# Local attention: the transposes of both token pairs between the sixth and the seventh projection

### What does this kernel compute?

```python
q = (hidden_states @ Wq).reshape(bsz, q_len, NUM_HEADS, HEAD_DIM).transpose(0, 2, 1, 3)
k = (hidden_states @ Wk).reshape(bsz, q_len, NUM_HEADS, HEAD_DIM).transpose(0, 2, 1, 3)
v = (hidden_states @ Wv).reshape(bsz, q_len, NUM_HEADS, HEAD_DIM).transpose(0, 2, 1, 3)
scores = jnp.einsum('bhqd,bhkd->bhqk', q, k) * SCALING + mask
attn = jax.nn.softmax(scores.astype(jnp.float32), axis=-1).astype(q.dtype)
out = jnp.einsum('bhqk,bhkd->bhqd', attn, v)
out = out.transpose(0, 2, 1, 3).reshape(bsz, q_len, NUM_HEADS * HEAD_DIM)
return out @ Wo
```

### What does the change do?

Both calls of `turn` stand after the sixth projection (`hh == 5`). Before, the turn of pair 0 stood after the fifth. Nothing else differs, on TensorE or on another engine.

```diff
                 for hh in range(HS):
                     next_projection(hh)
-                    if hh == HS - 4:
+                    if hh == HS - 3:
                         turn(s, 0)
-                    if hh == HS - 3:
                         turn(s, 1)
                     if hh >= HS - 2:
                         mix(s, unit, hh - HS + 2, first and half == 0)
```

### What did one profiled run look like?

One profiled execution on the slowest core, in us unless ns is written; L12 is line 12 of the kernel. 1 busy time (PEld: TensorE's weight loads), 2 busy tenths in 40 slices (PEclk: granted clock), 3 DMA queues, 4 the chain that ended last, 5 costly groups with the idle time before them and its releaser, 6 DMA issues. The chain is left out here.

```text
span 1588.6 us, 38014 instructions
## 1 busy us (share of the span) xinstructions
PE 1484.8 (93%) x14948; PEld 1397.0 (88%) x14948; DVE 929.3 (58%) x1715; ACT 795.0 (50%) x1388; POOL 351.2 (22%) x401
## 2 busy tenths in 40 slices
PE   7999999999999999999999998789999999786784
PEld 6999999999999999999999997679999999634463
DVE  4555555555555555555555556168889888653116
ACT  4565465465455455455456555155556666421214
POOL 1110110110110110110110110044444444342442
PEclk9999999999999999999999999699999999997997
DMA  6101101101101101101001001612112221300646
GB/s 215 51 1 34 33 0 33 33 0 33 33 0 33 32 1 33 27 6 33 23 10 33 14 13 40 177 38 58 48 50 59 59 59 50 109 14 17 159 92 215
DMA packets 89983, 78.25 MB, mean 49 GB/s; under 512 B 17184, under 2 KB 88400, under 8 KB 89936
## 3 DMA queue, kind: packets, MB, share of 16 engines
q1 hardware_dynamic: 86864, 73.39, 16.2%
q0 software_dynamic: 3072, 4.20, 1.6%
HBM read 58.56 MB, written 19.01 MB: 49 GB/s over the span
## 5 line engine op out<-in xcount | busy, mean ns | idle before, releaser
L614 DVE TENSOR_TENSOR a_mix_lo<-a_ps_mix,a_mix_hi 128x512 fp32r<-128x512 f32 x256 | 174.1, 690 | 221.7 <-ACT a_mix_hi L493 221.5
L418 PE MATMUL a_ps_qk<-a_xT_hi,a_wqk_hi 128*128 128x256 f32 x1024 | 298.3, 291 | 2.4 <-POOL a_xT_lo L288 2.3
L418 PE MATMUL a_ps_qk<-a_xT_hi,a_wqk_lo 128*128 128x256 f32 x1024 | 290.0, 283 | 0.0
L418 PE MATMUL a_ps_qk<-a_xT_lo,a_wqk_hi 128*128 128x256 f32 x1024 | 289.7, 283 | 0.0
L374 PE MATMUL a_ps_out<-a_wvo,a_mix_lo 128*128 128x256 f32 x1024 | 285.4, 279 | 0.0
L372 PE MATMUL a_ps_out<-a_wvo,a_mix_hi 128*128 128x256 f32 x1024 | 285.3, 279 | 0.0
L373 PE MATMUL a_ps_out<-a_wvo,a_mix_hi 128*128 128x256 f32 x1024 | 285.0, 278 | 0.0
L465 ACT ACTIVATE carried<-a_ps_qk 128x512 f32<-128x512 f32 x256 | 152.6, 596 | 257.6 <-PE a_ps_qk L418 255.7
L493 ACT ACTIVATE a_mix_hi<-a_ps_mix 128x512 fp32r<-128x512 f32 x256 | 148.5, 593 | 174.0 <-PE a_ps_mix L358 173.2
L418 PEld LDWEIGHTS a_ps_qk<-a_xT_hi,a_wqk_hi 128*128 128x128 f32 x1024 | 196.1, 191 | 5.0 <-issue 2.7
L418 PEld LDWEIGHTS a_ps_qk<-a_xT_lo,a_wqk_hi 128*128 128x128 f32 x1024 | 196.3, 192 | 0.0
(11 more groups left out here) (251 smaller groups left out, 3151.8 us busy)
## 6 DMA issues: line engine op xcount, KB each, us to landing
carried<-x SPq DMA_DIRECT2D x32, 256.0 KB, 4.3
a_xT_raw<-xT SPq DMA_DIRECT2D x16, 256.0 KB, 3.9
a_y_and_res<-x SPq DMA_DIRECT2D x16, 256.0 KB, 2.8
x<-a_y_and_res SPq DMA_DIRECT2D x16, 256.0 KB, 2.2
l_x_nat<-x SPq DMA_DIRECT2D x16, 256.0 KB, 2.9
l_x_res<-x SPq DMA_DIRECT2D x16, 256.0 KB, 3.0
x<-rows SPq DMA_DIRECT2D x16, 256.0 KB, 2.3
summed<-rows SPq DMA_DIRECT2D x16, 256.0 KB, 2.6
```

The lines of the kernel that those rows point to most:

```text
L418: last = pe.matmul(dst, w, v[:, c, :], start=(n == 0), stop=(n == 3 * KC - 1))
L614: dve.tensor_tensor(lo, src, hi, ALU.subtract).then_inc(mix_lo_done, 1)
```

### How long did it take before?

| | before |
|---|---|
| median of 3 runs, us | 1596.93 (1595.39 to 1597.7) |
| the profiled execution, us | 1590.36 |
| its span, us | 1588.6 |
| TensorE matmul busy, us | 1484.8 (93%) |
| VectorE busy, us | 929.3 (58%) |
| ScalarE busy, us | 795.0 (50%) |
| granted TensorE clock, mean | 0.966 |

### What was predicted before the run?

TensorE was taken to bound the local attention; 1.4 us later at the third mix, less about 0.2 us back at the fifth, nets 1.2 us in each of 31 steps, 37 us: 1634 us, range 1619 to 1648.

### What happened to the run time?

The kernel now needs 2.4% more time.

| | before | after |
|---|---|---|
| median of the runs, us | 1596.7 | 1634.47 (1633.01 to 1635.9) |
| after over before (95% interval) | | 1.0237 (1.0218 to 1.0255) |
| span of the profiled execution, us | 1588.6 | 1632.7 |
| TensorE matmul busy, us | 1484.8 (93%) | 1497.4 (92%) |
| TensorE matmuls idle ahead of mixes (L357), us | 2.2 | 33.5 |

What follows compares the result with a forecast made beforehand.

Steps and rivals of the forecast that it cites:

- TensorE sets the time here, step by step: Local attention: TensorE is busy 199.85 of 200 us, so the change counts through TensorE's gaps, once in each of 32 steps.
- ScalarE begins 1.4 us later: After the sixth projection's turn, ScalarE begins copying probabilities at about 625.45 instead of 624.06, 1.4 us later.
- The run of copies is unbroken up to the first mix result, and the third mix hangs on it: ScalarE shows no idle time from 624.06 to 628.18, so the third mix moves by 1.4 us, from 629.65 to near 631.05.
- About 0.2 us come back at the fifth mix: The gap ahead of TensorE's fifth mix, at 633.64, closes because ScalarE has caught up: about 0.2 us back per step.
- Joining the turns saves a restart of 0.1 us: On TensorE, one group of turns saves a restart of about 0.1 us, which only lengthens the third mix's wait.
- The way to not slower: ScalarE's chain has hidden slack, the 0.17 us gap is a restart, 0.1 us saved 31 times: 1594 us; faster 0.03, same 0.03.

### Why was the prediction right, and the step that missed?

The main cause of the slowdown: the first turn comes 1.4 us later, so ScalarE starts its unbroken run of copies 1.4 us later, and TensorE, which has hardly any idle time, waits for the end of that run at the third mix of every step. The prediction gave 1634 us; the kernel took 1634.47 us against 1596.7. The path was right, and so were the terms that make the time; that the two agree to half a microsecond is partly luck, as single runs lay between 1633.01 and 1635.9.

- **TensorE sets the time here, step by step.** It held. Between 100 and 960 us the profile after has TensorE busy for 832.13 of 860 us (859.34 before) at a granted clock of 1.00, that is at 2.4 GHz, and a step grew from 30.02 to 31.23 us; 31 steps make 37.5 us of the 37.8 measured.
- **ScalarE begins 1.4 us later.** It held: 1.39 us, counted from the first score of the step (1.44 in the other half of a unit). With both turns joined but left after the fifth projection, so that ScalarE isn't late, the kernel took 1603.82 us (the second turn waits 0.47 us for its softmax in every second step); with the turns apart but both one projection later it took 1632.94 us. The lateness makes the loss, and the joined group does not.
- **The run of copies is unbroken up to the first mix result, and the third mix hangs on it.** It held: from ScalarE's start to the third mix it is 5.59 us before and 5.60 after. TensorE's 1.02 us of idle time at that place is ended by the low part that VectorE makes from the first mix result. With TensorE's list left as the change has it, and only the first four mix results moved ahead in ScalarE's list and two copies that nothing needs soon moved behind them, the kernel took 1597.3 us, as before the change. The lateness itself isn't gone then: with the same order of ScalarE, but the first turn back after the fifth projection, it took 1584.16 us.
- **About 0.2 us come back at the fifth mix.** It held: before, the two starts there lie 0.32 us apart where 0.12 is usual; after, no gap is left at the fifth mix. From the third mix to the next scores it is 14.47 us before and 14.27 after. Net, 1.2 us a step was forecast, and 1.21 was measured.
- **Joining the turns saves a restart of 0.1 us.** This step missed: there is no restart to save. Two groups of four transposes take, from the first transpose to the second matmul behind each, 0.56 and 0.55 us, 1.11 in all; one group of eight takes 1.00 to its second matmul and 0.12 for the matmul spacing that it has one less of, 1.12 in all. The miss didn't move the time, since the prediction had put that saving into the wait for the third mix.
- **Two waits that the prediction left out.** The first mix and the eighth projection wait for ScalarE too: in one step 0.24 us start to start (649.82 to 650.06) and 0.16 (650.52 to 650.68), where 0.12 is usual. They cost nothing in the changed kernel, since the third mix waits longer behind them. With ScalarE's list reordered they are what is left, the 13 us between 1597.3 and 1584.16.
- **The way to not slower, that ScalarE's run has slack and the small gaps are mere restarts,** was wrong on both counts: the delay of 1.39 us arrived at the third mix in full, and with ScalarE's list reordered in the kernel before, the gap ahead of the third mix closed and the kernel took 1584.16 us, so that gap was a wait.

ScalarE kept the order of its list after the change: the first mix's last matmul began at 650.52 and took 0.28 us, yet its copy began only at 652.41, directly behind two copies of pair 1 that stood ahead of it in the list. The Trainium skill, in "TensorE: Matmul & The Clock Gate" under "Architectural detail: the array is 16× 32×32, not 1× 128×128", says that ScalarE and VectorE work strictly first in, first out; the trace agrees.

The span of the profiled execution grew by 44.1 us, where the timed runs grew by 37.8. The difference lies in the execution that was profiled before the change: it took 1590.36 us, 6.3 less than the median, and the one after took 1634.41 us, 0.06 off its median. Of the 44.1 us, 37.5 had come about by the last scores (976.1 before, 1013.6 after). Another 2.5 us came in the last step. It projects nothing ahead, so TensorE waits 5.00 us for the softmax in both profiles, and the clock falls to the lower of its two levels, 1.2 of 2.4 GHz: after the change it was at 0.50 from 1020 to 1030 us and at 0.98 from 1030 to 1041, before it at 0.73 from 982 to 990 and at 1.00 from 990 to 1001. (So the local attention runs to about 1002 us in the profile before, and not to 985.) The other 4 us came behind the local attention. In the eight profiled kernels the last step, up to the first matmul behind the local attention, took between 26.99 and 30.01 us: 29.74 with both turns early, and 26.99 in a kernel with both late. So this doesn't follow the change; why the lower level lasts longer in some executions is open.

### What carries over to other kernels?

Before a block of work is moved on the engine that sets the time, follow its first consumer on the other engine through that engine's whole list to the next thing that comes back: if that list shows no idle time, the delay arrives in full, even where the engine is busy only half the time (ScalarE: 50% of the span). Then look what stands in that list ahead of the result that is awaited and could stand behind it: moving the copies took 13 us off the kernel before, and 37 us (1634.47 to 1597.3) off the changed one. A short wait hides behind a longer one further on, so a repair of the longest wait brings back less than its size: closing the wait of 1.0 us at the third mix alone brought back 0.4 us a step.

### What did the runs show of the hardware that was not expected?

Going from transposes back to float32r matmuls cost TensorE nothing, though the timeline looks as if it did. Before the change a group of four transposes starting at 623.37 was followed by these (timeline of TensorE):

```profile
623.73 0.36 PE L418 MATMUL a_ps_qk<-a_xT_hi,a_wqk_hi 128*128 128x256 f32 x1
623.93 0.28 PE L418 MATMUL a_ps_qk<-a_xT_lo,a_wqk_hi 128*128 128x256 f32 x1
```

The second matmul starts 0.20 us after the first, where 0.12 is usual, and that looks like a restart of 0.08 us. But a group of four lasts 0.60 us and one of eight 1.03, so a transpose starts every 0.11 us, the last of the four at about 623.70. The first matmul starts only 0.03 us behind it. From the last transpose to the second matmul it is 0.23 us, just what one spacing of transposes (0.11) and one of matmuls (0.12) make. The group of eight shows the same: 0.79 us from its start to the first matmul behind it (647.64 to 648.43), which is seven spacings and 0.03 us, and 0.21 us to the next. So a long start-to-start distance is a loss only if the distance ahead of it isn't short by as much.
